# Four graph layers on one core: the pass of maxima rebuilt around shorter comparisons, and one matrix of the sum passes kept with the item innermost

### Which function is being tuned?

```python
# layer 0: for every node, the maximum over its incoming edges
seg_max = segment_max(h[src] - h[dst], dst)
# layer 1: a weighted sum over the incoming edges
lap = segment_sum(x[src] * adj_vals[:, None], dst)
# layer 2, three rounds: softmax over the incoming edges, then a weighted sum
e = leaky_relu(concat([z[src], z[dst], t]) @ Wa)
alpha = softmax of e within each dst
z_neighbor = segment_sum(z[src] * alpha[:, None], dst)
# layer 3: the same with four heads
```

### Which lines change?

In the pass of maxima, the item picks go from float32 products to sums of bfloat16 parts, the single-column products become transposes done later, node picks go one tile of 128 nodes to a round, and the comparisons start at round 9 of 49 instead of 15, in three groups of 20 items in place of four of 17 or 18. `lo_hot` is compared five items (640 columns) at a time. `hi_hot` is laid out [50, 20] with the item innermost, in HBM too, and `me` likewise; so the comparison and the product `me` have no broadcast in their innermost dimension, and TensorE reads the 50 columns of an item 20 elements (40 bytes) apart.

```diff
-SETUP_I = NPIECE + NNODEP + 1
-HOT_I = ITERS - SETUP_I
-HOT_N = [18, 18, 18, 17]
+HOT_I0 = 9
+HOT_G = NG - 1
+HOT = 20
+CB = CI // HOT
+SPLIT = 5
+WORK_I = NPIECE + NT + 1
...
+            for b, of in ((4, [self.code16[:, n] for n in range(PARTS)]), (5, [self.lo16_c]), (6, [self.tile16[:, n] for n in range(2)])):
+                n = PIECE + (b == 6)
+                for p, part in enumerate(of):
+                    for c in range(CH):
+                        last = nc.tensor.matmul(ps[:, b * BANK:b * BANK + n], part[:, c, :], hot[:, c, 0:n],
+                                                start=p == 0 and c == 0, stop=p == len(of) - 1 and c == CH - 1)
...
-        v.tensor_tensor(self.lo_hot[:, g, 0:n, :], wide(self.iota_l, P), self.lo16[:, at].unsqueeze(2).to_broadcast([P, n, P]),
-                        ALU.is_equal)
-        v.tensor_tensor(self.hi_hot[:, g, 0:n, :], wide(self.iota_c, HIREL),
-                        self.key16[:, at].unsqueeze(2).to_broadcast([P, n, HIREL]), ALU.is_equal).then_inc(self.pairs_made.sem, 1)
+        at = bass.ds((i * HOT_G + g - 1) * HOT, HOT)
+        for n in range(0, HOT, SPLIT):
+            here = bass.ds((i * HOT_G + g - 1) * HOT + n, SPLIT)
+            v.tensor_tensor(self.lo_hot[:, g - 1, n:n + SPLIT], self.iota_l[:].unsqueeze(1).to_broadcast([P, SPLIT, P]),
+                            self.lo16[:, here].unsqueeze(2).to_broadcast([P, SPLIT, P]), ALU.is_equal)
+        v.tensor_tensor(self.hi_hot[:, g - 1], self.iota_c[:], self.key16[:, at].unsqueeze(1).to_broadcast([P, HIREL, HOT]),
+                        ALU.is_equal).then_inc(self.pairs_made.sem, 1)
...
-                for i in range(SETUP_I):
+                for i in range(WORK_I):
                     for g in range(NG):
                         scan_group(i, g)
...
+                        if g == 0:
+                            if i:
+                                dve.wait_ge(self.hot_used.sem, used0 + i)
+                                self._work_read(dve, i - 1)
+                            if i < WORK_I - 1:
+                                self._work_build(dve, i)
+                        elif i >= HOT_I0:
+                            if i > HOT_I0:
+                                dve.wait_ge(self.pairs_kept[g].sem, keep0 + (i - HOT_I0) * 32)
+                            self._hot_build(dve, i - HOT_I0, g)
...
-            self.me = sb("me", [P, 2, PARTS, CI, HIREL], BF16)
+            self.me = sb("me", [P, 2, PARTS, CB, HIREL, HOT], BF16)
...
-                        last = v.tensor_tensor(me[:, s, n], hi_hot[:, s], self.e3[:, n, ch * CI:(ch + 1) * CI].unsqueeze(2).to_broadcast(
-                            [P, CI, HIREL]), ALU.mult)
+                        last = v.tensor_tensor(me[:, s, n], hi_hot[:, s], self.e3[:, n, ch * CI:(ch + 1) * CI].rearrange(
+                            "p (b n) -> p b n", b=CB).unsqueeze(2).to_broadcast([P, CB, HIREL, HOT]), ALU.mult)
...
-                                    last = nc.tensor.matmul(ps[:, at:at + HIREL], lo_hot[:, s, item, :], me[:, s, part, item, :],
+                                    last = nc.tensor.matmul(ps[:, at:at + HIREL], lo_hot[:, s, item, :],
+                                                            me[:, s, part, item // HOT, :, item % HOT],
```

More of the change, by code:

```diff
@@ L73 @@
 NPIECE = ITEMS // PIECE
-NODEP = 3
-NNODEP = -(-NT // NODEP)
-SETUP_I = NPIECE + NNODEP + 1
-HOT_I = ITERS - SETUP_I
-HOT_N = [18, 18, 18, 17]
-HOT = sum(HOT_N)
-ALL_ITEMS = HOT * HOT_I
+HOT_I0 = 9
[4 more added lines that the diff above has]
+WORK_I = NPIECE + NT + 1
+assert (ITERS - HOT_I0) * HOT_G * HOT == ITEMS
 LATE_INDEX = 8 * FARIDX
@@ L474, in edge_lists @@
         self.v_rank_d = self.dram("v_rank_d", [NP, 2 * HEADS])
-        self.l_d = self.dram("l_d", [P, ALL_ITEMS * P], BF16)
-        self.m_d = self.dram("m_d", [P, ALL_ITEMS * HIREL], BF16)
+        self.l_d = self.dram("l_d", [P, ITEMS * P], BF16)
+        self.m_d = self.dram("m_d", [P, ITEMS * HIREL], BF16)
         pad = EP - E
@@ L518, in edge_work @@
     def edge_work(self):
[L520 to L523, removed]
+        self.code16 = self.sb("code16", [CT, PARTS, CH, P], BF16)
+        self.lo16_c = self.sb("lo16_c", [CT, CH, P], BF16)
+        self.tile16 = self.sb("tile16", [CT, 2, CH, P], BF16)
+        self.dst16 = self.sb("dst16", [CT, 2, CH, P + 1], BF16)
+        self.first_i, self.next_i, self.first_n, self.next_n = (
+            self.sb(n, [CT, CH]) for n in ("first_i", "next_i", "first_n", "next_n"))
         self.node_p = self.sb("node_p", [P, NT])
-        self.key16, self.lo16 = (self.sb(n, [P, ALL_ITEMS], BF16) for n in ("key16", "lo16"))
-        self.iota_l = self.sb("iota_l", [P, P], BF16)
+        self.key16, self.lo16 = (self.sb(n, [P, ITEMS], BF16) for n in ("key16", "lo16"))
         by_b = lambda v: v.rearrange("(p j) -> p j", p=P)
@@ L601, in _edge_structure @@
         src_f, hi_f, rel_f = (self.sb(n, [CT, CH, P]) for n in ("src_f", "hi_f", "rel_f"))
-        next_s, number = self.sb("next_s", [CT, CH], I32), self.sb("number", [P, NT], I32)
+        next_s, number, tile_f = self.sb("next_s", [CT, CH], I32), self.sb("number", [P, NT], I32), self.sb("tile_f", [CT, CH])
+        it_f = self.sb("it_f", [CT, CH, P])
         made = self.pool_done.at
@@ L626, in _ @@
             link(v.tensor_copy(src_f[:], src_c[:]))
-            link(v.tensor_copy(self.lo_f[:], lo_i[:]))
-            link(v.tensor_copy(self.tile_f[:], tile_c[:]))
+            link(v.tensor_copy(self.lo16_c[:], lo_i[:]))
+            link(v.tensor_copy(tile_f[:], tile_c[:]))
             link(v.tensor_copy(self.node_p[:], number[:]))
-            link(v.tensor_copy(self.tile_b[:], self.tile_f[:].unsqueeze(2).to_broadcast([CT, CH, P])))
-            link(v.tensor_copy(self.dst_t[:, :, 0:P], dst_c[:]))
@@ L632, in _ @@
-            link(v.tensor_copy(self.dst_t[:, :, P], self.tile_f[:]))
+            link(v.tensor_copy(self.tile16[:, 1], tile_f[:, 0:1].unsqueeze(2).to_broadcast([CT, CH, P])))
+            link(v.tensor_copy(self.tile16[:, 0], tile_f[:].unsqueeze(2).to_broadcast([CT, CH, P])))
+            link(v.tensor_tensor(self.tile16[:, 0], tile_f[:].unsqueeze(2).to_broadcast([CT, CH, P]), self.tile16[:, 1], ALU.subtract))
             link(v.tensor_copy(self.first_n[:], dst_c[:, :, 0]))
             link(v.tensor_copy(self.next_n[:], next_c[:]))
+            link(v.tensor_scalar(lo_i[:], dst_c[:], P // 2 - 1, None, ALU.bitwise_and))
@@ L636, in _ @@
+            link(v.tensor_copy(self.dst16[:, 1, :, 0:P], lo_i[:]))
+            link(v.tensor_copy(it_f[:], dst_c[:]))
+            link(v.tensor_tensor(self.dst16[:, 0, :, 0:P], it_f[:], lo_i[:], ALU.subtract))
+            link(v.tensor_copy(self.dst16[:, :, :, P], self.tile16[:, :, :, 0]))
             link(v.tensor_scalar(lo_i[:], dst_c[:], 1, None, ALU.bitwise_and))
+            link(v.scalar_tensor_tensor(out=self.code16[:, 2], in0=hi_f[:], scalar=float(REL), in1=lo_i[:], op0=ALU.mult, op1=ALU.add))
@@ L643, in _ @@
-            link(v.tensor_tensor(self.code_f[:], self.code_f[:], lo_i[:], ALU.add))
-            link(v.tensor_tensor(self.next_i[:], next_s[:], self.tile_f[:], ALU.add))
+            link(v.tensor_tensor(it_f[:], tile_f[:].unsqueeze(2).to_broadcast([CT, CH, P]), hi_i[:], ALU.add))
+            link(v.tensor_copy(self.first_i[:], it_f[:, :, 0]))
+            link(v.tensor_copy(hi_i[:], it_f[:]))
+            link(v.tensor_scalar(lo_i[:], hi_i[:], CODE - 1, None, ALU.bitwise_and))
+            link(v.tensor_tensor(it_f[:], it_f[:], lo_i[:], ALU.subtract))
@@ L645, in _ @@
+            link(v.tensor_scalar(self.code16[:, 0], it_f[:], float(CODE), None, ALU.mult))
+            link(v.tensor_scalar(self.code16[:, 1], lo_i[:], float(CODE), None, ALU.mult))
+            link(v.tensor_scalar(next_s[:], next_c[:], 1, None, ALU.logical_shift_right))
+            link(v.tensor_tensor(self.next_i[:], next_s[:], tile_f[:], ALU.add))
             link(v.tensor_scalar(self.next_i[:], self.next_i[:], 1.0, None, ALU.add))
@@ L647, in _ @@
             link(v.memset(self.first_n[0:1, 0:1], 0.0))
-            link(v.tensor_copy(self.iota_l[:], self.iota_w[:, 0:P]))
         window_d = self.dram("window_d", [1, TILES], I32)
@@ L900, in max_pass @@
             self.mask = self.sb("mask", [P, NG, G * P], BF16)
[L901 to L905, removed]
+            self.hot = self.sb("hot", [CT, CH, PIECE + 1], BF16)
+            self.lo_hot, self.hi_hot = self.sb("lo_hot", [P, HOT_G, HOT, P], BF16), self.sb("hi_hot", [P, HOT_G, HIREL, HOT], BF16)
+            self.iota_l, self.iota_c = self.sb("iota_l", [P, P], BF16), self.sb("iota_c", [P, HIREL, HOT], BF16)
+            self.tile_w = self.sb("tile_w", [P, ITEMS + 1])
+            self.at_most, self.equal = (self.sb(n, [P, P]) for n in ("at_most", "equal"))
             self.item_p, self.last_f = self.sb("item_p", [P, NGI]), self.sb("last_f", [P, NT])
+            self.late = self.sb("late", [P, NT])
```

(140 more changed lines are left out.)

6 lines of the change are left out of this document (1 added, 5 removed).

### What does the profiler show before the change?

One profiled execution on the slowest core, in us unless ns is written; L12 is line 12 of the kernel. 1 busy time (PEld: TensorE's weight loads), 2 busy tenths in 40 slices (PEclk: granted clock), 3 DMA queues, 4 the chain that ended last, 5 costly groups with the idle time before them and its releaser, 6 DMA issues. The chain is left out here.

```text
span 6701.6 us, 152511 instructions
## 1 busy us (share of the span) xinstructions
PE 3878.5 (58%) x55887; PEld 3479.2 (52%) x55888; DVE 4497.1 (67%) x6817; ACT 1230.3 (18%) x1757; POOL 2990.4 (45%) x2001
## 2 busy tenths in 40 slices
PE   1874222222499557489757399576598365306771
PEld 1664222221298446379746389565498255306771
DVE  3246666664599647699657699377798299466774
ACT  0001000000255200055300155200355000000000
POOL 1347888883144210147410157300186277706773
PEclk8776555555799755599855599755799655558995
DMA  3125666662177234277445377244476277514331
GB/s 78 52 76 149 210 211 214 209 207 88 66 266 264 91 99 157 89 257 264 153 131 158 125 260 261 88 159 145 167 263 243 56 220 221 162 43 117 105 105 38
DMA packets 511053, 1050.25 MB, mean 157 GB/s; under 512 B 79466, under 2 KB 268608, under 8 KB 479961
## 3 DMA queue, kind: packets, MB, share of 16 engines
q1 hardware_dynamic: 432696, 903.13, 40.4%
q0 software_dynamic: 63776, 118.45, 7.0%
q10 hardware_dynamic: 14400, 26.22, 1.0%
HBM read 828.37 MB, written 224.09 MB: 157 GB/s over the span
## 5 line engine op out<-in xcount | busy, mean ns | idle before, releaser
L676 POOL DMA_INDIRECT rows<-table,idx_now x1568 | 1767.5, 1127 | 860.6 <-issue 447.6
L1303 DVE TENSOR_TENSOR me<-hi_hot,e 128x2000 bf16<-128x2000 bf16 x720 | 1557.9, 2242 | 116.4 <-PE ps L1352 94.4
L1512 PE MATMUL ps<-u,lo_hot 128*128 128x25 bf16 (+1 forms) x9408 | 812.7, 205 | 613.7 <-DVE hi_mask L1535 334.9
L1329 ACT COPY mix<-ps 128x500 f32<-128x500 f32 x960 | 945.3, 1149 | 694.1 <-PE ps L1352 692.8
L1399 POOL DMA_INDIRECT agg<-by_item,to_node x120 | 769.5, 6412 | 619.4 <-ACT by_item L1320 591.7
L1352 PE MATMUL ps<-me,lo_hot 128*128 128x50 bf16 x28800 | 804.6, 186 | 183.6 <-DVE me L1303 83.2
L1352 PEld LDWEIGHTS ps<-me,lo_hot 128*128 128x128 bf16 x28800 | 795.3, 98 | 212.6 <-DVE me L1303 87.9
L1512 PEld LDWEIGHTS ps<-u,lo_hot 128*128 128x128 bf16 x9408 | 566.8, 111 | 647.0 <-issue 470.9
L1517 PE MATMUL ps<-v,rel_hot 128*128 x6272 | 848.1, 189 | 0.3
L1517 PEld LDWEIGHTS ps<-v,rel_hot 128*128 128x128 bf16 x6272 | 669.6, 114 | 61.3 <-issue 0.4
L1083 DVE TENSOR_TENSOR_SCAN scan<-mask,scan,ps 128x512 f32<-128x512 bf16 x196 | 250.4, 1277 | 601.5 <-PE ps L1137 599.9
(11 more groups left out here) (347 smaller groups left out, 4794.3 us busy)
## 6 DMA issues: line engine op xcount, KB each, us to landing
lo_hot<-l_d SPq DMA_DIRECT2D x240, 1280.0 KB
hi_hot<-m_d SPq DMA_DIRECT2D x240, 500.0 KB
lo_b<-lo_d SPq DMA_DIRECT2D x392, 256.0 KB
rel_b<-rel_d SPq DMA_DIRECT2D x392, 256.0 KB
l_d<-lo_hot SPq DMA_DIRECT2D x102, 576.0 KB, 4.3
scan_d<-back SPq DMA_DIRECT2D x196, 256.0 KB, 3.4
ahead<-rows ACTq DMA_DIRECT2D x100, 256.0 KB
early<-ahead SPq DMA_DIRECT2D x100, 256.0 KB
```

The lines of the kernel that those rows point to most:

```text
L676: nc.gpsimd.indirect_dma_start(out=self.rows[:, t, :], out_offset=None, in_=table, in_offset=bass.IndirectOffsetOnAxis(ap=self.idx_now[:, ...
L1303: last = v.tensor_tensor(me[:, s, n], hi_hot[:, s], self.e3[:, n, ch * CI:(ch + 1) * CI].unsqueeze(2).to_broadcast([P, CI, HIREL]), ALU.mult)
L1329: nc.scalar.copy(mix[:, g % 2, :, :, b * BI:(b + 1) * BI].rearrange("p h r i -> p i h r"), ps[:, at:at + BI * HIREL].rearrange("p (i h r) ...
L1512: nc.tensor.matmul(ps[:, at:at + ku * NT], self.lo_hot[:, h, c], u3[:, n].rearrange("p k i -> p (k i)"), start=n == 0, stop=n == 2)
```

### How long did it take before?

| | |
|---|---|
| time, median of 3 runs | 6692.3 us (6689.29 to 6701.36) |
| profiled execution | 6703.39 us, span 6701.6 us |
| busy: TensorE, VectorE, ScalarE, GpSimd | 58%, 67%, 18%, 45% of the span |
| pass of maxima, seen in windows of 100 us | about 140 to 1575 us |
| the four sum passes | about 440 us each, the first from about 1810 to 2250 us |
| the product `me` (line 1303) | 720 x 2242 ns = 1557.9 us of VectorE |
| gathers of rows (line 676) | 1568 in 1767.5 us of GpSimd |

### Faster or slower?

Change in run time: +30.4%.

The changed kernel takes 8727.14 us (median of 4 runs, 8725.54 to 8732.48) against 6694.48 us for the kernel before in the same comparison: ratio 1.3037, 95% interval 1.3014 to 1.3059. The profiled executions have spans of 6701.6 us before and 8723.6 us after, 2022.0 us apart.

A forecast was written before the change was run, and what follows sets the result against it. GpSimd was taken to pace the pass of maxima, and a nearly full TensorE to limit gains in the four sum passes. 6692 - 245 - 85 gave about 6360 us, range 6270 to 6760.

The forecast's parts named there:

- the pass of maxima: The stretch before the sum passes, run once at GpSimd's pace: forecast to fall from 1391 to 1146 us, 245 us less.
- rounds that pick items: Five item rounds in the pass of maxima: bfloat16 picks were to bring each from 50 to about 25 us, saving 125 us.
- the 0.4 us that was forecast: Pass of maxima: a gather beginning under a 640-column comparison would wait some 0.4 us, not 2; about 23.5 us a round.
- The product on VectorE: Sum passes: with both operands contiguous in the inner dimension, the 2.24 us product of 2000 columns should take about half.
- The 85 us: Gain from the faster product over four sum passes, some 20 us each, because TensorE is nearly as full as VectorE.
- The step that failed: Sum passes: the forecast sum added no cost for TensorE reading its 50 columns 40 bytes apart.
- the strongest way to the other side: Sum passes: strided read halves TensorE's rate, 27.9 to about 42 ns, about 90 us a pass, near 6810 us; slower 0.27.

### Why was the prediction wrong?

The main cause of the measured outcome: TensorE reads the 50 columns of each short product 40 bytes apart instead of side by side, and a short matmul then takes 92.7 ns instead of 27.9. With that read alone put back to adjacent columns the kernel took 6449.85 us instead of 8727.14; with that read alone put into the kernel before it took 9004.54 us instead of 6696.98.

The prediction was 6360 us, from three steps.

The pass of maxima, forecast 245 us shorter, became 295.8 us shorter. Its mechanism was right: rounds that pick items take about 25 us as forecast (their first picks begin at 173.04, 198.28, 222.85, 248.76 and 273.68 us), and a gather that meets a comparison of 640 columns has a median of 1.17 us, where one that met 2176 or 2304 columns had 2.96. Its mean, 1.45 us, is some 0.5 us above the 0.94 of an undisturbed gather, close to the 0.4 us that was forecast. That the size came out so near is in part luck: the sum left out the comparison of the high bits, and with the old layout of that one back the work up to the first sum pass became only 214.7 us shorter.

The product on VectorE, forecast at half its time, went from 2242 to 1196 ns. The 85 us that this should have freed in the four sum passes did not come: with the adjacent read and the fast product the passes took 44 us more than before. TensorE's waits for the product fell, from 83.2 to 48.4 us, but time in which it stopped with no releaser in the profile rose from 19.0 to 146.7 us, for a reason that stays open. Against a run with the old layout, the adjacent read and such stops as well, the fast product was worth some 33 us.

The step that failed is the one the sum did not hold: that TensorE would read the 50 columns at their old price. The prediction named the strided read as the strongest way to the other side and gave slower 0.27, but priced it at half rate, 42 ns a matmul, 90 us a pass and 6810 us. That was low by its own words: half the rate of 27.9 ns is 55.8 ns, about 200 us a pass and some 7250 us. The read costs 92.7 ns, 3.3 times the old time. And a second effect was missing: with such reads TensorE's granted clock spends part of every pass at 0.50 (1.2 GHz) instead of 1.00 (2.4 GHz), 0.66 to 0.68 on average where it was 0.95 in the first pass before, and the float32 matmuls behind, which read adjacent columns, go from 872.6 to 1417.7 us in all. With the read alone put back the clock was 0.97 in the fourth pass and these matmuls took 877.8 us. Of the 2317.5 us that the passes grew, 1865 are the short matmuls, 545 these, and some 89 us of idle time came off.

A price from rows would have been hard to find, since no matmul of the kernel before reads a narrow moving operand (the one whose columns stream through TensorE) with a large step; but the chance could have weighed more. TensorE was busy for 404.64 of 440 us (1810 to 2250 us before), so a step that can only slow TensorE stood against one that could free at most the 39 us it sat idle before the short matmuls of that pass.

The Trainium skill, "Advanced Engine Details and Errata", Memory Cachelines, says that a different 16-byte line for each access costs a penalty, and that at least two hits on a line are needed to absorb the access latency. The direction and the 16 bytes agree with the runs (the cost stops growing at a step of 16 bytes); two hits were not enough here: 25 pairs of columns, two on each line, cost 49.0 ns against 27.9 for adjacent columns.

### What carries over to other kernels?

A layout that suits one engine is paid by the next reader: before an operand is stored with another index innermost, look at how the fullest engine walks through it. The layout here halved VectorE's product where TensorE had no time to give, and made TensorE's short matmuls 3.3 times as long. If both must be served, a step of two bfloat16 columns was nearly free for TensorE (29.4 ns), a step of four was not (50.0); what VectorE's product would take in a layout with such a step was not tried. And long VectorE operations beside GpSimd's gathers look worth cutting: at 640 columns instead of 2176 or 2304 a gather that met one had a median of 1.17 us instead of 2.96. The cut was not tried alone.

### What did the runs show of the hardware?

With 50 columns throughout, the time of a bfloat16 matmul follows the number of 16-byte stretches per partition that its moving operand touches, and not the distance between the columns:

| columns | stretches of 16 bytes | ns a matmul |
|---|---|---|
| adjacent | about 7 | 27.9 |
| step 2 (4 bytes) | 12.5 | 29.4 |
| step 4 (8 bytes) | 25 | 50.0 |
| 25 pairs, 40 bytes apart | 25 | 49.0 |
| step 6 (12 bytes) | 37.5 | 71.6 |
| step 8, 12, 20 (16 to 40 bytes) | 50 | 92.8, 92.9, 92.8 |
| step 16, 32 (32, 64 bytes) | 50 | 94.2, 88.6 |

From 25 to 50 stretches that is (92.8 - 50.0) / 25 = 1.71 ns each; the line through both points gives 71.4 ns at 37.5, where 71.6 was measured. Below about 12 stretches something else sets the time, near 28 ns. At a step of 20 columns the time is the same at a granted clock of 1.00 and 0.50 (91.5 and 91.4 ns from start to start). The steps of 16 and 32 columns lie 1.5% above and 4.5% below the 92.8 ns; why stays open.

A second surprise lies in GpSimd's scatters of the sum passes: those of layer 2 took 6412 ns in the kernel before and 996 ns in the changed kernel. Groups of the kernel before, of the changed kernel, and of the kernel before with the read 40 bytes apart:

```profile
L1399 POOL DMA_INDIRECT agg<-by_item,to_node x120 | 769.5, 6412 | 619.4 <-ACT by_item L1320 591.7
...
L1415 POOL DMA_INDIRECT agg<-by_item,to_node x120 | 119.5, 996 | 2984.0 <-ACT by_item L1335 2964.8
...
L1399 POOL DMA_INDIRECT agg<-by_item,to_node x120 | 119.8, 998 | 2989.0 <-ACT by_item L1320 2969.8
```

The third row has the slow product with its broadcast (2237 ns) and scatters of 998 ns, so the slow product alone does not make them long. What differs is whether a scatter begins while a product runs. Of the 160 scatters of all four passes in the kernel before, 89 did, and took 9.96 us on average; the other 71 took 1.00 us. In the changed kernel, where VectorE waits for most of each pass, none did. With the adjacent read and the fast product 9 did, and took 1.28 us on average; with the old layout and the slow product 106 did, and took 5.15 us. In the kernel before the long scatters were not free. One of 19.78 us began at 2972.61 us and held the next back; ScalarE's copy then waited 17.21 us for scatters, and TensorE 9.70 us for ScalarE to empty its results. The kernel before has nine such waits of ScalarE (143.4 us) and 81.1 us in which TensorE waits for ScalarE's copies; with the adjacent read and the fast product both are gone.
